# A gated attention and mixture-of-experts block on one core: 36 products a pair in place of 48, expert masks without one-hot rows, and a new order at three places

### What is the reference?

```
def _L0_xattn_ref(k, v, q, ssm_kernel, D, head_dim):      # k = v = ctx, q = layernorm(x)
    kv = jnp.einsum('bhil,bhjl->bijhl', k_, v_)            # 8 x 8 products a head
    kv_f = jnp.fft.rfft(kv, n=fft_size)
    kernel_f = jnp.fft.rfft(ssm_kernel, n=fft_size)
    y = jnp.fft.irfft(kv_f * kernel_f, n=fft_size)[..., :L]
    out = y + kv * D[None, None, None, :, None]
    out = jnp.einsum('bijhl,bhil->bjhl', out, q_)
...
def _L0_ffn_ref(hidden_states, ...):                       # E, K, F = 32, 4, 176
    x = w_norm * (xf * jax.lax.rsqrt(var + EPS))
    probs = jax.nn.softmax(x @ w_router, axis=-1)
    w_topk, sel = jax.lax.top_k(probs, K)
    ...                                                    # each token goes to its K experts
    y = jnp.einsum('ecf,efh->ech', jax.nn.silu(g) * u, w_down)
    out = jnp.zeros((T, Hq), x.dtype).at[tok].add(gath * wv[:, None])
    sh = jax.nn.silu(x @ sw_gate) * (x @ sw_up) @ sw_down
    return inp + (out + jax.nn.sigmoid(x @ w_shared_gate) * sh)
...
x = x + tanh(g_xattn) * _L0_xattn_ref(ctx, ctx, layernorm(x), ...)
x = x + tanh(g_ffn) * _L0_ffn_ref(layernorm(x), ...)
```

### What does the change do?

- `products` writes 36 columns a head: nine for each pair of channels u (0 to 3). They are the pair's own three products, then its two with the other pair of its half, then four with the other half. It is 4 POOL instructions of 128, 64, 128 and 256 elements in place of 3 of 256; a conv matmul has 4 x 36 = 144 columns (in steps of 16 in `Y`) in place of 192; `mult` is 5 DVE instructions of 256, 128, 128, 256 and 256 elements in place of 3 of 256, 256 and 512.
- The masks: `top_index` with its index search, cast and one-hot rows `oh` goes, and so does the sum over them. `match_replace` overwrites the four maxima in a copy of the logits, and a comparison of the copy with the logits gives M. In `token_slots` the product with `oh` and the sum over it become a product with M and four `max`.
- The first chain (t = 0): `top` and all behind it on DVE a step later (p = 5, 6, 7 in place of 4, 5, 6), the first `send` at the start of g = 2, and the second halves of `out_tr` and `xn_transposes` in bank `pu`, so that they don't wait until `pm` is read.
- The last chain (t = 3): new order on PE, DVE and ACT; the exponentials of all four tiles in one instruction on logits that DVE has shifted; `xn_low` moved from POOL to DVE (`last_low`).
- `CLOSE` from 21 to 27; sum 2 is added after the last expert, around the first four end units.
- `q_coef(1)` on DVE after the first `mult`.

```diff
+UB, UN, US = 4, 9, 16
+NPAIR = UB * UN
 HPARTS = 4
 NPRE, NW, NX, NO = 5, 16, 8, 8
-CLOSE, MIX = 21, 25
+CLOSE = 27
...
-            return pd if t == G - 1 and half else pm
+            if half and t in (0, G - 1):
+                return pd if t else pu
+            return pm
...
-                o = kv[:, p % KVR].rearrange("m e (a r t) -> m e a r t", a=3, r=4)
-                for blk, (lo, hi) in enumerate(((0, 0), (0, 4), (4, 4))):
-                    i0 = k[:, :, lo:lo + 4].rearrange("m e (r t) -> m e r t", t=1).broadcast_to([P, 16, 4, 4])
-                    i1 = k[:, :, hi:hi + 4].rearrange("m e (t r) -> m e t r", t=1).broadcast_to([P, 16, 4, 4])
-                    ins = pool.tensor_tensor(o[:, :, blk], i0, i1, ALU.mult)
-                ins.then_inc(s["kv_ready"], 1)
+                o = kv[:, p % KVR]
+                twos = o.rearrange("m e u n -> m (e u) n")
+                kt = k.rearrange("m e (u r) -> m (e u) r", r=2)
+                pool.tensor_tensor(twos[:, :, 0:3:2], kt, kt, ALU.mult)
+                pool.tensor_tensor(twos[:, :, 1:2], kt[:, :, 0:1], kt[:, :, 1:2], ALU.mult)
+                fours = o.rearrange("m e (b s) n -> m (e b) s n", s=2)
+                kf = k.rearrange("m e (b w s) -> m (e b) w s", w=2, s=2)
+                pool.tensor_tensor(fours[:, :, :, 3:5],
+                                   kf[:, :, 0].rearrange("m e (s t) -> m e s t", t=1).broadcast_to([P, 32, 2, 2]),
+                                   kf[:, :, 1].rearrange("m e (s t) -> m e s t", s=1).broadcast_to([P, 32, 2, 2]), ALU.mult)
+                pool.tensor_tensor(o[:, :, :, 5:9],
+                                   k[:, :, 0:4].rearrange("m e (u t) -> m e u t", t=1).broadcast_to([P, 16, 4, 4]),
+                                   k[:, :, 4:8].rearrange("m e (u t) -> m e u t", u=1).broadcast_to([P, 16, 4, 4]), ALU.mult
+                                   ).then_inc(s["kv_ready"], 1)
...
+                    if g == 2 and p == 0:
+                        send(0, 0)
...
-                    if p == 7:
+                    if p == 7 and t:
...
-            for c in range(2):
-                xn_low(G - 1, c)
...
+            def last_exps(t):
+                act_e.wait_ge(s["lg_ready"], t + 1)
+                own(act_e.activation(ez[:], lg[:, :, K + E], ACT.Exp, scale=-1.0))
+                act_e.activation(ez[:], ez[:], ACT.Copy, bias=1.0)
+                act_e.wait_ge(s["shifted"], 1)
+                act_e.activation(ex[:], ex[:], ACT.Exp).then_inc(s["exp_done"], 1)
...
             silu(LATE + 2)
+            lg_copy(t)
             for c in range(2):
                 xn_high(t, c)
-            lg_copy(t)
             silu(LATE + 3)
-            exps(t)
+            last_exps(t)
             silu(LATE + 4)
...
-                y = Y[:, 2 * (p % 2):2 * (p % 2) + 2, :].rearrange("l a (e n) -> l (a e) n", n=64)[:, :, 0:48]
-                y = y.rearrange("l e (a r t) -> l e a r t", a=3, r=4)
...
...
-                qs = [q[:, :, 4 * i:4 * i + 4].rearrange("l e (t r) -> l e t r", t=1) for i in range(2)]
...
-                dve.tensor_tensor(z[:, :, 0:4, 0:4], y[:, :, 0], qs[0].broadcast_to([P, 16, 4, 4]), ALU.mult)
-                dve.tensor_tensor(z[:, :, 4:8, 0:4], y[:, :, 1].rearrange("l e r t -> l e t r"),
-                                  qs[0].broadcast_to([P, 16, 4, 4]), ALU.mult)
-                dve.tensor_tensor(z[:, :, :, 4:8], y[:, :, 1:3].rearrange("l e a r t -> l e (a r) t"),
-                                  qs[1].broadcast_to([P, 16, 8, 4]), ALU.mult).then_inc(s["y_used"], 1)
...
+                dve.tensor_tensor(zt[:, :, :, 0:2], y(0, (US, 64), (1, 2), (1, 2)), qt.broadcast_to([P, 64, 2, 2]), ALU.mult)
+                dve.tensor_tensor(zf[:, :, 1, :, 2:4], y(3, (2 * US, 32), (1, 2), (US, 2)),
+                                  qf[:, :, 0:1].broadcast_to([P, 32, 2, 2]), ALU.mult)
+                dve.tensor_tensor(zf[:, :, 0, :, 2:4], y(3, (2 * US, 32), (US, 2), (1, 2)),
+                                  qf[:, :, 1:2].broadcast_to([P, 32, 2, 2]), ALU.mult)
+                dve.tensor_tensor(z[:, :, 4:8, 4:8], y(5, (UB * US, 16), (1, 4), (US, 4)),
+                                  qh[:, :, 0:1].broadcast_to([P, 16, 4, 4]), ALU.mult)
+                dve.tensor_tensor(z[:, :, 0:4, 4:8], y(5, (UB * US, 16), (US, 4), (1, 4)),
+                                  qh[:, :, 1:2].broadcast_to([P, 16, 4, 4]), ALU.mult).then_inc(s["y_used"], 1)
...
-            def top_index(t):
+            def top_masks(t):
                 dve.wait_ge(s["topk_ready"], t + 1)
-                for b in range(GB):
-                    ins = dve.max_index(ix[:, b, :], mx[:, b, :], lg[:, b, 0:E])
-                ins.then_inc(s["ix_done"], 1)
-                dve.wait_ge(s["ix_done"], t + 1)
-                link(dve.tensor_copy(ixf[:], ix[:]))
-                link(dve.tensor_tensor(oh[:], iota_e[:].rearrange("p (a b e) -> p a b e", a=1, b=1).broadcast_to([P, GB, K, E]),
-                                       ixf[:, :, 0:K].rearrange("p b (k e) -> p b k e", e=1).broadcast_to([P, GB, K, E]),
-                                       ALU.is_equal))
-
-            def top_masks(t):
+                if t == 0:
+                    dve.wait_ge(s["consts"], 1)
+                link(dve.tensor_copy(top4[:, :, 0:K], mx[:, :, 0:K]))
+                for b in range(GB):
+                    ins = dve.match_replace(left[:, b], top4[:, b], lg[:, b, 0:K + E], TAKEN)
+                ins.then_inc(s["taken_done"], 1)
+                dve.wait_ge(s["taken_done"], t + 1)
                 if t:
                     dve.wait_ge(s["rank_done"], t)
-                with nc.allow_low_precision(reason="sums of zeros and at most one 1"):
-                    dve.tensor_reduce(M[:], oh[:].rearrange("p b k e -> p b e k"), AX.X, ALU.add).then_inc(s["m_ready"], 1)
+                dve.tensor_tensor(M[:], left[:, :, K:], lg[:, :, K:K + E], ALU.not_equal).then_inc(s["m_ready"], 1)
+
+            def shift(t):
+                dve.wait_ge(s["topk_ready"], t + 1)
+                dve.tensor_tensor(ex[:], lg[:, :, K:K + E], mx[:, :, 0:1].broadcast_to([P, GB, E]), ALU.subtract
+                                  ).then_inc(s["shifted"], 1)
+
+            def last_low(t):
+                for c in range(2):
+                    dve.wait_ge(s["xnT_high"], 2 * t + c + 1)
+                    dve.tensor_tensor(xnT[LO][:, t % 2, c], xnT_f[:, c], f32(xnT[HI][:, t % 2, c]), ALU.subtract
+                                      ).then_inc(s["xnT_low"], 1)
...
+                if t == G - 1:
+                    link(dve.tensor_reduce(esum[:], ex[:], AX.X, ALU.add))
...
-                link(dve.tensor_tensor(pk[:], oh[:], rk[:].rearrange("p b (k e) -> p b k e", k=1).broadcast_to([P, GB, K, E]), ALU.mult))
-                link(dve.tensor_reduce(dst[:], pk[:], AX.X, ALU.add))
+                link(dve.tensor_tensor(rk[:], rk[:], M[:], ALU.mult))
+                for b in range(GB):
+                    ins = dve.max(dst[:, b, :], rk[:, b, :])
+                link(ins)
...
+                dve.tensor_copy(dsu[:, t % 2].rearrange("p (b k) -> p b k", b=GB), dst[:, :, 0:K]).then_inc(s["dst_ready"], 1)
+
...
+                else:
+                    q_coef(1)
...
-                    if p == 4:
+                    if p == (4 if t else 5):
                         top(t)
-                        top_index(t)
-                    if p == 5:
                         top_masks(t)
+                    if p == (5 if t else 6):
                         token_gates(t)
-                    if p == 6:
+                    if p == (6 if t else 7):
...
             token_shift(t)
             use(LATE + 1)
+            top(t)
+            shift(t)
+            top_masks(t)
             use(LATE + 2)
-            top(t)
-            top_index(t)
-            top_masks(t)
+            token_slots(t)
             use(LATE + 3)
             token_gates(t)
-            token_slots(t)
+            last_low(t)
...
-                if e == MIX - 1:
-                    dve.wait_ge(s["base_ready"], G)
-                    dve.wait_ge(s["down_used"], GB * (G - 1))
-                if MIX <= e < MIX + 2 * G - 1:
-                    pair_mark[0, e - MIX] = mark(add_sum(2, e - MIX))
-            pair_mark[0, 2 * G - 1] = mark(add_sum(2, 2 * G - 1))
+            dve.wait_ge(s["base_ready"], G)
+            dve.wait_ge(s["down_used"], GB * (G - 1))
+            for k in range(G):
+                pair_mark[0, 2 * k] = mark(add_sum(2, 2 * k))
+                use(UNITS_END[k])
+                pair_mark[0, 2 * k + 1] = mark(add_sum(2, 2 * k + 1))
...
-            for k in UNITS_END[0:NJ - 2]:
-                use(k)
...
-                    yv = Y[:, 2 * (p % 2) + hh, :].rearrange("l (c b n) -> l c b n", c=2, b=GB)[:, :, :, 0:48]
-                    kvv = kv[:, p % KVR].rearrange("m (c b h) n -> m c b h n", c=2, b=GB)[:, :, :, hh]
```

(9 more changed lines are left out.)

41 lines of the change are left out of this document (23 added, 18 removed).

### Where does the old version spend its time?

One profiled execution on the slowest core, in us unless ns is written; L12 is line 12 of the kernel. 1 busy time (PEld: TensorE's weight loads), 2 busy tenths in 40 slices (PEclk: granted clock), 3 DMA queues, 4 the chain that ended last, 5 costly groups with the idle time before them and its releaser, 6 DMA issues.

```text
span 328.0 us, 4893 instructions
## 1 busy us (share of the span) xinstructions
PE 288.8 (88%) x1482; PEld 238.8 (73%) x1482; DVE 209.5 (64%) x510; ACT 123.7 (38%) x350; POOL 201.5 (61%) x234
## 2 busy tenths in 40 slices
PE   1999868597999989999699699999999999999970
PEld 0988758586998778998478477667777777777750
DVE  2689994994859997689953822125445544585285
ACT  2438344872267401339024910043433333321100
POOL 2899996568188957785377577405566554466200
...
GB/s 197 255 302 262 303 273 385 386 284 233 1 72 39 72 36 72 36 64 43 12 178 308 254 21 2 43 103 178 255 255 250 259 281 296 233 161 64 166 355 282
DMA packets 53321, 59.64 MB, mean 182 GB/s; under 512 B 6666, under 2 KB 48902, under 8 KB 53296
## 3 DMA queue, kind: packets, MB, share of 16 engines
...
...
## 4 chain that ended last, share of the span: by engine, by line
PE 54%; SPq 15%; DVE 14%; DMA 11%; issue 3%; ACT 1%; DVEq 0%; POOLq 0%
PE Y L1180 12%; PE pg L1026 7%; PE pu L1026 6%; SPq L298 5%; DMA arena<-in_ctx_dram 5%; PE Y L1199 4%; PE pd L1199 4%; SPq L288 3%; SPq L294 3%; PE pu L1059 3%; PE pg L1059 3%; DVE arena L759 3%; PE Y L1014 2%; DVE x_sb L948 2%; PE Y L1016 2%
## 5 line engine op out<-in xcount | busy, mean ns | idle before, releaser
L386 POOL DMA_INDIRECT dispatched<-rows,dsu x64 | 63.8, 996 | 30.2 <-issue 19.5
L459 POOL DMA_INDIRECT expert_sum<-arena,ide x32 | 50.3, 1573 | 46.4 <-DVE arena L938 30.5
L376 POOL TENSOR_TENSOR arena<-arena 128x256 f32<-128x256 f32 x96 | 57.0, 630 | 3.7 <-ACT arena L473 3.3
L1014 PE MATMUL Y<-arena 128*128 128x192 f32 x128 | 33.5, 344 | 9.2 <-DVE arena L751 9.2
L759 DVE TENSOR_REDUCE arena<-arena 128x128 f32<-128x1024 f32 x32 | 38.7, 1212 | 0.2
L769 DVE TENSOR_TENSOR act<-silu,pu 128x512 f32<-128x512 f32 x20 | 13.7, 686 | 34.0 <-PE pu L1026 28.5
L925 DVE TENSOR_TENSOR arena<-arena,Y 128x176 f32<-128x176 f32 x32 | 10.8, 338 | 34.2 <-ACT arena L670 34.2
L536 ACT ACTIVATE silu<-pg 128x512 f32<-128x512 f32 x20 | 11.9, 595 | 54.4 <-PE pg L1026 54.4
L1015 PE MATMUL Y<-arena 128*128 128x192 f32 x128 | 32.2, 334 | 0.0
L1016 PE MATMUL Y<-arena 128*128 128x192 f32 x128 | 32.0, 332 | 0.0
L1014 PEld LDWEIGHTS Y<-arena 128*128 128x128 f32 x128 | 22.3, 197 | 12.8 <-issue 10.9
...
## 6 DMA issues: line engine op xcount, KB each, us to landing
...
```

The costliest lines, as they stand in the source:

```text
L376: ins = pool.tensor_tensor(o[:, :, blk], i0, i1, ALU.mult)
L386: pool.indirect_dma_start(buf, bass.IndirectOffsetOnAxis(ap=dsu[:, t % 2, j:j + 1], axis=0), rows[:, t % 2, j // K, :], None, bounds_check ...
L459: pool.indirect_dma_start(accs[a], bass.IndirectOffsetOnAxis(ap=ide[:, e % NO:e % NO + 1], axis=0), ye[:, e % NO, :], None, compute_op=ALU ...
L1014: pe.matmul(yv[:, 0], TT[:, h, P:L], kvv[:, 0], start=True, stop=True)
```

### What were the times without the change?

| | |
|---|---|
| time, median of 3 runs | 329.95 us (329.45 to 331.01) |
| the profiled execution's own time | 329.79 us |
| its span | 328.0 us |
| PE busy | 288.8 us (88% of the span) |
| DVE busy | 209.5 us (64%) |
| POOL busy | 201.5 us (61%) |
| ACT busy | 123.7 us (38%) |
| last chain's x transposes to the last output | from 163.47 us |
| first expert's transpose on PE | 214.95 us |
| last expert's rows ready on DVE | 297.5 us |

### What happened to the run time?

The edit saved 3.0% of the run time.

The changed kernel took 320.35 us in the median of 4 runs (317.98 to 325.79), against 329.7 for the kernel before. The run of 325.79 us is over 1.5% above the fastest and is left out of the ratio, which is 0.9695 with a 95% interval of 0.9615 to 0.9774. The profiled execution has a span of 317.9 us and a time of 319.66. Forecast were 315.8 and 317.6, and a range of 312.5 to 324.5.

A forecast was written before the change was run, and what follows sets the result against it. Transfers bound up to 79.3 us, then PE and DVE in turn, PE through units and experts, DVE at the end. Terms -1.0 + 1.7 - 5.5 - 5.0 - 2.4 = -12.2 gave 317.6 us, range 312.5 to 324.5.

The forecast's parts named there:

- 1 and 2, conv and mult: PE's conv matmuls and DVE's mult: 0.49 us saved a conv, DVE pays 0.14 us more a pair.
- (c): Rival: a conv record on PE stays at 0.16 us, DVE's 0.14 remains; time 321.8 us; chance 0.06.
- (d): Rival: short runs out of PSUM cost DVE two beats an element, mult 2.47 us; time 333.6 us; chance 0.06.
- 3, products: POOL's products, 576 elements in four instructions: hidden by the pairs `kv` holds, nothing taken.
- 4, masks: Masks and slots on DVE: 3.70 us out and 1.38 in, so 2.3 saved a chain.
- 5, before the load: Stretch up to 79.3 us: earlier start of SP's load chain, -1.0 us (bounds -1.5 and 0).
- I take +1.7: PE idle before 79.3 us then runs at the 1.2 GHz level: +1.7 us lost (bounds 0 and 1.8).
- 6, the middle: From 79.3 us to the last transposes: last reduce at -5.5 us (bounds -2.3 and -8.4).
- From the masks of g = 2 on it gains again (-3.5 at the start of g = 3): Step in the middle: PE, held to 0.4 us at p = 3 of g = 2, reaches -3.5 by g = 3.
- 7, the last chain: PE's last chain: holes of 2.15 and 1.1 us close, slow clock goes for 1.8; -5.0 (bounds -3.0 and -6.0).
- the slow clock of 176 to 196: Part of the last chain's gain on PE: the low clock goes with the holes, 0.09 x 20 = 1.8 us.
- 8, the end: DVE's final adds: 16 without waits, results at 320.7 against 323.18, -2.4 us (bounds 0 and -3.5).

The follow-up runs named there:

- e6: Changed kernel with the one-hot masks and slots of before, in the new places; 320.74 us, ratio 0.9817.
- e7: Changed kernel with the four loads of sum 2 spread, each waiting for one more expert (28 to 31); 314.92 us, ratio 0.9674.
- e1: Kernel before with the 36 products alone (products, conv, mult), all else as before; 326.88 us, ratio 0.9916.
- e3: Changed kernel with sum 2 closed at expert 21 and its adds among the last experts, as before; 320.04 us, ratio 0.9671.
- e4: Changed kernel with the last chain's order of before on PE, DVE and ACT, its two subtractions on POOL again; 319.98 us.
- e9: Changed kernel with the loads of sum 2 spread and the sum closed at expert 24, five of its adds among the experts; 318.41 us.
- e10: Changed kernel with 20 thrown-away transposes on PE ahead of the last out_tr(3); 317.98 us.
- e12: Changed kernel with both the spread loads of sum 2 and the 20 thrown-away transposes; 314.58 us, ratio 0.9628.
- e5: Changed kernel with the first chain as before (maxima and first send a step earlier, shared bank, coefficients first); 318.92 us, ratio 0.9733.
- e8: Changed kernel with ACT's coefficients and base rows of the last chain moved one silu later; 318.49 us.
- e11: Changed kernel with ACT in place of DVE copying the four maxima in the first three chains; 320.44 us.
- e2: Changed kernel with 48 products again; masks, orders and sums stay new; 322.47 us.

### Why was the prediction right, and where it wasn't?

The time was right within 0.7% (319.66 profiled, 317.6 forecast), and what bounds each stretch was read rightly: the transfers up to the context load, PE and DVE in turn behind it, PE in the last chain, DVE at the end. The sizes were not as good. All three gains behind the load came out smaller than forecast (-3.5, -4.2 and -1.2 against -5.5, -5.0 and -2.4), and the loss of 1.7 us to the clock, which would have made it worse, didn't come in this execution. Out_tr(3), forecast "near 158", came at 158.71 by luck: the clock loss that stayed away made up for a middle that gained 2.0 us too little.

1 and 2, conv and mult: right to 0.01 us. Rivals (c) and (d) fell with them. A conv record with 144 columns costs in proportion to its columns, and mult instructions with runs of two and four elements out of PSUM cost what their number of elements says.

3, products: 1.56 us a pair in place of 1.75, and nothing of it is seen on the path.

4, masks: forecast were 2.3 us a chain. Measured are 2.0 to 2.1 against the kernel before in each of the first three chains, and 1.0 to 2.2 against e6. For the copy, "at most the cast's 0.50, I take 0.2" was wrong as a bound: it took 1.17 and 1.75 us in two chains. It fits the rule of the Trainium skill (SBUF — State Buffer, Who interferes with whom) that a copy can take both ports of DVE and then shares one with GpSimd. Each of the two ended when a POOL instruction did (58.07 and 58.03, 102.95 and 102.92).

5, before the load: -1.27 measured against -1.0. The working behind it was better than this trace shows. It reckoned that the PE transpose for which SP's chain waits comes 1.5 us sooner, but in the changed kernel it stood at 25.02, where the kernel before has 24.95. What held it was the clock: 0.70 from 18 to 20 us and 0.50 from 20 to 22, where the kernel before has 1.00. That transpose in the kernel before, in the changed kernel (with an earlier one at the low clock above it) and in e7:

```profile
24.95 0.38 PE L992 MATMUL pd<-ident,arena 128*128 128x128 f32 x2
```

```profile
20.22 0.63 PE L1031 MATMUL pd<-ident,arena 128*128 128x128 f32 x2
...
25.02 0.38 PE L1031 MATMUL pd<-ident,arena 128*128 128x128 f32 x2
```

```profile
23.36 0.38 PE L1033 MATMUL pd<-ident,arena 128*128 128x128 f32 x2
```

In the eight executions with 36 products and full clock there (e1, e3, e4, e6, e7, e9, e10, e12) the transpose stands at 22.8 to 23.6, and PE starts on the late load at 77.0 in the mean. In the four with the low clock (the changed kernel, e5, e8, e11) it stands at 25.0 to 25.3 and PE starts at 78.0; in the two with 48 products (before, e2) at 24.7 to 25.0 and 79.1. So the shorter convs bring the load some 2 us sooner when the clock holds and 1 when it doesn't. Within the first group PE's start still spreads over 3.2 us, so this is a difference of means and no more. "I take +1.7" for the clock behind the load: it didn't come in this execution, and in e1, e9 and e10 it did, at 1.6. The price was right; whether it is paid varies.

6, the middle: -5.5 forecast, -3.5 measured, of which masks and orders give 2.2 and the products 1.3. The step that failed is "From the masks of g = 2 on it gains again (-3.5 at the start of g = 3)". The conv for which PE waits at 118.14 came 1.9 us sooner, counted from the load, and out_tr(3) 3.5. Of the masks' 2.3 us only 1.1 came through in g = 2: the first reduce of g = 3 starts 45.7 us behind the load in the changed kernel and 46.8 in e6. In this chain the cheap copy took 1.75 us. Two more steps of it are slow, and three were slow before the change too. DVE in g = 2, the kernel before and then the changed one:

```profile
103.45 1.17 DVE L832 CAST ixf<-ix 128x32 f32<-128x32 uint32 x1
...
109.35 1.33 DVE L850 SCALAR_TENSOR_TENSOR rows<-ex,tg,esum 128x128 f32<-128x128 f32 x1
...
113.89 2.19 DVE L860 TENSOR_TENSOR ge<-rk,limit 128x128 f32<-128x128 f32 x1
```

```profile
107.09 1.27 DVE L888 SCALAR_TENSOR_TENSOR rows<-ex,tg,esum 128x128 f32<-128x128 f32 x1
...
111.63 1.76 DVE L898 TENSOR_TENSOR ge<-rk,limit 128x128 f32<-128x128 f32 x1
```

With the copy the three steps sum to 4.78 us in the changed kernel, and to 4.69 in the one before. In other chains the same steps take as little as 0.17 to 0.35 each. The cast's "0.50 on average" hid this: it is 0.18 to 0.34 in three chains and 1.17 in this one. The three steps of the changed kernel end within 0.2 us of the end of a POOL instruction (108.36 and 108.20, 113.39 and 113.24 beside the copy's). So the stepping let DVE run freely where POOL paces it, and e11 shows what follows: a DVE that comes 0.8 us sooner to such a step waits 0.7 longer in it. No run moved POOL's own instructions, so how much of the missing 2.0 us these steps are in all stays open.

7, the last chain: -5.0 forecast, -4.2 measured. The waits and the clock account for it. PE's waits in it sum to 4.79 us before (0.78, 1.08, 2.15, 0.78) and 2.30 after (0.68, 0.81, 0.81), which is 2.5 less. The hole of 2.15 and the 1.08 at the rank sums closed as forecast; the 0.81 for ACT's silu is what wasn't counted, though e8, which removed it, gained nothing that can be seen. The other 1.7 are "the slow clock of 176 to 196": the kernel before was granted 0.66 from 190 to 195 and the changed one 1.00. But that is no effect of the edits that is shown, since e1, with the order and masks of before, has 1.00 there too, and 48.89 in place of 51.48. The edits alone are worth less. Compared with executions whose clock fell at about the same time, the order gives 1.2 to 1.6 (e4) and the masks 0.9 to 1.3 (e6), and both together 1.6 to 2.1 (e1 against the changed kernel and e5).

8, the end: -2.4 forecast, -1.2 in the trace, -1.3 over the executions. "Should start at 301 to 303" needed adds that don't wait. The last add started 89.1 us behind the first expert (before 89.9), since one add took 8.7 us beside the 2 MB of sum 2.

Open: why the clock falls in some executions behind the same wait and not in others, and how much of the 51.48 was that. For it the kernel before would have to be profiled several times.
